# Four layers of graph network on one core: an fp32 transpose and two fp32 helper products move from TensorE to VectorE blocks and DRAM trips

**Trace summary.** One profiled execution on the slowest core, in us unless ns is written; L12 is line 12 of the kernel. 1 busy time (PEld: TensorE's weight loads), 2 busy tenths in 40 slices (PEclk: granted clock), 3 DMA queues, 4 the chain that ended last, 5 costly groups with the idle time before them and its releaser, 6 DMA issues.

```text
span 2307.3 us, 43017 instructions
## 1 busy us (share of the span) xinstructions
PE 2236.8 (97%) x14084; PEld 2001.9 (87%) x14084; DVE 1708.2 (74%) x3673; ACT 1358.1 (59%) x3122; POOL 1055.6 (46%) x1369
## 2 busy tenths in 40 slices
PE   6798999999999999999999999999999999999999
PEld 4587888989889898988989898898988989898898
DVE  5767677786867878687786868778686887868665
ACT  3436465565656556566665656656564665656456
POOL 2144454444445444444445445445444544454453
PEclk9899999999999999999999999999999999999999
DMA  7725143242423324242342424324252333424000
GB/s 169 180 71 100 47 95 83 71 92 59 98 61 79 83 71 93 58 99 67 74 92 61 92 60 97 78 68 91 58 100 61 84 82 73 92 59 95 24 15 19
DMA packets 622243, 181.76 MB, mean 79 GB/s; under 512 B 548607, under 2 KB 587495, under 8 KB 622023
## 3 DMA queue, kind: packets, MB, share of 16 engines
q1 hardware_dynamic: 620871, 177.90, 34.2%
q0 software_dynamic: 480, 1.07, 0.3%
q10 hardware_dynamic: 672, 0.05, 0.0%
HBM read 161.48 MB, written 17.43 MB: 78 GB/s over the span
## 4 chain that ended last, share of the span: by engine, by line
PE 87%; DVE 4%; issue 2%; DMA 2%; POOL 2%; SPq 1%; ACT 1%; ACTq 0%; DVEq 0%; POOLq 0%
PE ps L1103 28%; PE ps L1104 27%; PE ps L1105 27%; PE ps L1215 1%; DVE y L1004 1%; PE ps L1274 1%; PE ps L1266 1%; SPq L554 1%; POOL sq_sum L691 1%; DVE h_lo L1010 1%; PE ps L1171 1%; DVE blocks L957 1%; DMA v_b<-in_L_gnn_b 1%; DVE sq_sum L1074 0%; PE ps L1160 0%
## 5 line engine op out<-in xcount | busy, mean ns | idle before, releaser
L1103 PE MATMUL ps<-adj_hi,h_hi 128*128 128x512 f32 x1536 | 619.1, 403 | 32.3 <-DVE h_lo L1010 30.7
L1105 PE MATMUL ps<-adj_hi,h_lo 128*128 128x512 f32 x1536 | 607.1, 395 | 0.0
L1104 PE MATMUL ps<-adj_lo,h_hi 128*128 128x512 f32 x1536 | 607.0, 395 | 0.0
L691 POOL TENSOR_TENSOR sq_sum<-sq_sum,sq 128x256 f32<-128x256 f32 x384 | 323.6, 843 | 255.5 <-ACT sq L824 239.7
L1103 PEld LDWEIGHTS ps<-adj_hi,h_hi 128*128 128x128 f32 x1536 | 289.8, 189 | 85.7 <-DVE h_lo L1010 36.3
L1105 PEld LDWEIGHTS ps<-adj_hi,h_lo 128*128 128x128 f32 x1536 | 289.0, 188 | 70.4
L1104 PEld LDWEIGHTS ps<-adj_lo,h_hi 128*128 128x128 f32 x1536 | 289.8, 189 | 47.0
L824 ACT ACTIVATE sq<-ps,b_col 128x256 f32<-128x256 f32 x512 | 214.3, 471 | 154.6 <-PE ps L1105 57.3
L1103 PE MATMUL ps<-ac_hi,w_hi 128*128 128x256 f32 x1024 | 289.8, 283 | 4.8 <-DVE ac_lo L1063 4.2
L1103 PE MATMUL ps<-w_hi,act_hi 128*128 128x256 f32 x1024 | 291.3, 285 | 1.6 <-DVE tail L1094 1.6
L1105 PE MATMUL ps<-w_hi,act_lo 128*128 128x256 f32 x1024 | 288.9, 282 | 0.0
(11 more groups left out here) (135 smaller groups left out, 5137.5 us busy)
## 6 DMA issues: line engine op xcount, KB each, us to landing
plain<-in_adj SPq DMA_DIRECT2D x256, 256.0 KB, 2.7
blocks<-in_adj SPq DMA_DIRECT2D x1024, 64.0 KB, 2.3
out_x<-tail SPq DMA_DIRECT2D x64, 256.0 KB, 2.2
x_rows<-in_x SPq DMA_DIRECT2D x16, 512.0 KB, 3.9
x_rows<-in_x SPq DMA_DIRECT2D x16, 384.0 KB
v_w<-in_L_gnn_W SPq DMA_DIRECT2D x10, 512.0 KB, 5.8
stage<-in_L_gnn_W SPq DMA_DIRECT2D x2, 1024.0 KB, 6.2
x_rows<-in_x SPq DMA_DIRECT2D x16, 103.0 KB
```

The costliest lines, as they stand in the source:

```text
L691: nc.gpsimd.tensor_tensor(sq_sum[:, :], sq_sum[:, :], sq[:, q, :], ALU.add).then_inc(sum_ok, 1)
L1103: nc.tensor.matmul(o, w_hi, m_hi, start=start, stop=False, skip_group_check=skip)
L1104: nc.tensor.matmul(o, w_hi, m_lo, start=False, stop=False, skip_group_check=skip)
L1105: return nc.tensor.matmul(o, w_lo, m_hi, start=False, stop=stop, skip_group_check=skip)
```

**Timings so far.**

| what | before |
|---|---|
| median of 3 runs | 2306.59 us |
| the profiled execution's own time | 2309.39 us |
| its span in the trace | 2307.3 us |
| TensorE matmul busy | 2236.8 us (97%) |
| VectorE busy | 1708.2 us (74%) |
| ScalarE busy | 1358.1 us (59%) |
| GpSimd busy | 1055.6 us (46%) |
| mean share of the DMA engines in use, 95 to 2200 us | 0.34 |
| granted TensorE clock, 95 to 2200 us | 1.00 |

**Reference program.**

```python
def _L2_gnn_ref(x, adj, weight, bias):
    adj_norm = adj / (jnp.sum(adj, axis=-1, keepdims=True) + EPS)
    h_neigh = jnp.einsum('bnm,bmf->bnf', adj_norm, x)
    h_concat = jnp.concatenate([x, h_neigh], axis=-1)
    h = jnp.einsum('bnk,ko->bno', h_concat, weight) + bias
    return jax.nn.relu(h)

def _L3_gnn_ref(x, adjacency, epsilon, W1, b1, rms_weight, W2, b2):
    neighbor_sum = jnp.einsum('bnm,bmd->bnd', adjacency, x)
    agg = epsilon * x + neighbor_sum
    h = jnp.einsum('bnd,dh->bnh', agg, W1) + b1
    h = jax.nn.silu(_rmsnorm(h, rms_weight))      # mean square over the 1024 hidden features of a node
    out = jnp.einsum('bnh,hd->bnd', h, W2) + b2
    return out

# each layer L: h = relu(layernorm(x)); x = x + layer_L(h, adj, ...)
```

**Patch.** Layer 2's h goes to DRAM from `y` in rows (`h_store`), comes back in the same way as blocks of the adjacency (`ld` 16 to 19 of each graph) and is turned by VectorE (`turn` 16 to 19); ScalarE takes the ReLU and the high part from there, VectorE the low part. It is no longer multiplied by the degree on GpSimd: the neighbour's half of the product (`w`) is written first, VectorE divides it by the degree and adds the bias in place (`degmul`), and the self half is accumulated on it afterwards (`ws`). The sums of squares are turned in 32 x 32 blocks by VectorE and summed, go to DRAM and come back on every partition (`part_out`, `part_in`), are added up on VectorE, and the factor is spread by another turn of blocks (`rms_rows`). All order tables are new, and some early buffers lie elsewhere. Cut to its core:

```diff
-        ring_of = {("w", 1, 0): 0, ("w", 1, 1): 2, ("ht", 2, 0): 4, ("w", 2, 0): 6, ("ht", 2, 1): 8,
-                   ("w", 2, 1): 10}
+        ring_of = {("w", 1, 0): 0, ("w", 1, 1): 2, ("w", 2, 0): 4, ("w", 2, 1): 6}
...
+                    else:
+                        c, d = divmod(n - 2 * NT, ND)
+                        for pair in (2 * c, 2 * c + 1):
+                            sp.wait_ge(h_out[pair], 16 * (g + 1))
+                        rows = h_rows[c * HALF:(c + 1) * HALF, d * P:(d + 1) * P]
+                    block = rows.rearrange("(f j) (q i) -> q j f i", j=32, i=32)
...
+                elif kind == "h_store":
...
+                    sp.dma_start(h_rows[pair * CH:(pair + 1) * CH, :].rearrange("(t p) d -> p t d", p=P),
+                                 y[:, 2 * pair % TH:2 * pair % TH + 2, :]).then_inc(h_out[pair], 16)
...
+                elif kind == "part_out":
...
+                    sp.dma_start(node_sums, part[:, :]).then_inc(part_out, 16)
+                elif kind == "part_in":
...
+                    for to in range(4):
+                        sp.dma_start(parts[32 * to:32 * to + 32, :, :], node_sums.rearrange("(q i) f -> i q f", i=32)).then_inc(part_in, 16)
...
-                elif kind == "hs":
...
-                    for t in (2 * pair, 2 * pair + 1):
-                        nc.gpsimd.tensor_scalar(hs[:, t % 2, :], y[:, t % TH, :], 0.0, deg[:, 1, t:t + 1],
-                                                ALU.max, ALU.mult).then_inc(hs_ok, 1)
...
-                    nc.scalar.activation(ht_hi[:, d, :], bank(RING[d]), ACT.Copy).then_inc(ht_hi_ok, 1)
+                    nc.scalar.activation(ht_hi[:, d, :], turned[:, n % 2, :], ACT.Relu).then_inc(ht_hi_ok, 1)
...
+                elif kind == "sq_turn":
...
+                    nc.vector.transpose(sq_turned, sq_sum[:, :]).then_inc(sq_turn_ok, 1)
...
+                    nc.vector.reduce_sum(part[:, :], sq_turned.rearrange("p (f j) -> p f j", j=32), axis=AX.X).then_inc(part_ok, 1)
                 elif kind == "msq":
...
-                    nc.vector.tensor_scalar(msq[:, :], bank(hid_of(g, c)[1][0], 2), 1.0 / H, RMS_EPS, ALU.mult, ALU.add).then_inc(msq_ok, 1)
...
+                    nc.vector.reduce_sum(msq[:, :], parts[:, :, :].rearrange("p q f -> p f q"), axis=AX.X).then_inc(total_ok, 1)
...
-                    for q in range(2):
-                        last = nc.vector.tensor_scalar(rms_rows[:, q, :], ident[:, :], 0.0, rms[:, q:q + 1], ALU.mult, ALU.add)
...
+                    nc.vector.transpose(rms_rows[:, :].rearrange("p (f j) -> p f j", j=32),
+                                        rms[:, :].unsqueeze(2).broadcast_to([P, CHB, 32])).then_inc(rms_rows_ok, 1)
...
-                elif kind == "ht":
...
-                            last = nc.tensor.transpose(bank(RING[d])[:, at], hs[:, q, d * P:(d + 1) * P], ident[:, :])
...
-                                three(o, ht_hi[:, d, at], ht_lo[:, d, at], wb_hi[:, d, :], wb_lo[:, d, :], d == 0, False)
-                                last = three(o, pt_hi[:, d, at], pt_lo[:, d, at], wb_hi[:, ND + d, :], wb_lo[:, ND + d, :], False, d == ND - 1)
+                                last = three(o, pt_hi[:, d, at], pt_lo[:, d, at], wb_hi[:, ND + d, :], wb_lo[:, ND + d, :],
+                                             q == 0 and d == 0, False, skip=True)
...
+                elif kind == "ws":
...
+                    pe.wait_ge(scaled_p_ok, upto(g, TH, 2 * c + p + 1))
...
+                            last = three(o, ht_hi[:, d, at], ht_lo[:, d, at], wb_hi[:, d, :], wb_lo[:, d, :], False, d == ND - 1, skip=True)
...
-                        last = nc.tensor.matmul(bank(hid_of(g, c)[1][0])[:, q:q + 1], sq_sum[:, q * P:(q + 1) * P], ones[:, 0:1], start=True, stop=True)
...
-                        last = nc.tensor.matmul(bank(hid_of(g, c)[1][1])[:, q * P:(q + 1) * P], rms_rows[:, q, :], ident[:, :], start=True, stop=True)
```

More of the change, by code:

```diff
@@ L49, in gnn_stack @@
     F0, F1 = SPACES[0][0], SPACES[1][0]
+    CHB = 2 * P // 32
+    h_rows = nc.dram_tensor("h_rows", (N, D), f32, kind="Internal").ap()
+    UNITS = 2 * NT + 2 * ND
+    node_sums = nc.dram_tensor("node_sums", (P, CHB), f32, kind="Internal").ap()
     ctx = ExitStack()
@@ L69, in gnn_stack @@
         epsilon_col, eps_ident = sb("epsilon_col", [P, 1]), sb("eps_ident", [P, P])
-        adj_hi, adj_lo = sb("adj_hi", [P, NT, N], f32r), sb("adj_lo", [P, NT, N], f32r)
+        adj_hi = sb("adj_hi", [P, NT, N], f32r)
+        with ExitStack() as over:
+            sb("before_v_u", [P, NT * N - 2 * D], scope=over)
+            v_u = sb("v_u", [max(nodes * per_tile for nodes, per_tile, _ in SPACES), 2, D], scope=over)
+        adj_lo = sb("adj_lo", [P, NT, N], f32r)
         blocks = sb("blocks", [P, 4, HALF])
@@ L130, in gnn_stack @@
         act_hi, act_lo = sb("act_hi", [P, 2, 2, CH], f32r), sb("act_lo", [P, 2, 2, CH], f32r)
[L131 to L134, removed]
+        sq_turned, rms_rows = sq[:, 0, :], sb("rms_rows", [P, CH])
+        fixed = sb("fixed", [P, 2, P])
+        part, parts = sb("part", [P, CHB]), sb("parts", [P, 4, CHB])
+        msq, rms = sb("msq", [P, CHB]), sb("rms", [P, CHB])
         def f(view):
@@ L173, in gnn_stack @@
         y_ok, h_hi_ok, h_ok = sem("y_ok"), sem("h_hi_ok"), sem("h_ok")
-        hs_ok = sem("hs_ok")
+        scaled_p_ok, ws_mm, h_out = sem("scaled_p_ok"), sem("ws_mm"), [sem(f"h_out{p}") for p in range(NT // 2)]
         agg_mm = sem("agg_mm")
@@ L186, in gnn_stack @@
         sum_ok = sem("sum_ok")
-        col_mm, msq_ok, rms_ok, rms_rows_ok, bcast_mm = (sem(n) for n in ("col_mm", "msq_ok", "rms_ok", "rms_rows_ok", "bcast_mm"))
+        sq_turn_ok, part_ok, part_out, part_in = sem("sq_turn_ok"), sem("part_ok"), sem("part_out"), sem("part_in")
+        total_ok, msq_ok, rms_ok, rms_rows_ok = sem("total_ok"), sem("msq_ok"), sem("rms_ok"), sem("rms_rows_ok")
         scaled_ok = sem("scaled_ok")
@@ L192, in gnn_stack @@
         X_DMAS = 2
-        RING_USES = 12
+        RING_USES = 8
         PAIRS = NH // 2
@@ L241, in gnn_stack @@
-                sum.0.3@-1 rms.0@-1 tail.5@-1 xb.0@-2 tail.6@-1 tail.7@-1 xb.1@-2 sum.1.0@-1 sum.1.1@-1 rstd.1.1@-2 sum.1.2@-1
+                rms.3@0 fsum.6@-1 fsum.7@-1 sum.0.0@-1 sum.0.1@-1 sum.0.2@-1 sum.0.3@-1 tail.4@-1 rstd.1.0@-2 xb.0@-2
+                tail.5@-1 rms.0@-1 xb.1@-2 sum.1.0@-1 tail.6@-1 tail.7@-1 xb.2@-2 xb.3@-2 sum.1.1@-1 rstd.1.1@-2 sum.1.2@-1
+                sum.1.3@-1 rms.1@-1 rstd.2.0@-2 sum.2.0@-1 xb.4@-2 sum.2.1@-1 xb.5@-2 fsum.0@-2 xb.6@-2 sum.2.2@-1 fsum.1@-2
+                sum.2.3@-1 xb.7@-2 rstd.2.1@-2 rms.2@-1 fsum.2@-2 sum.3.0@-1 rstd.3.0@-2 fsum.3@-2 sum.3.1@-1 sum.3.2@-1
@@ L242, in gnn_stack @@
+                sum.3.3@-1 fsum.4@-2 tail.0@-2 tail.1@-2 fsum.5@-2 tail.2@-2 rstd.3.1@-2 tail.3@-2
             """,
             "act": """
-                pt_hi.3.0.1@0 act_hi.3.1@1 adj_hi.4@-1 fix_hi.6@0 silu.3.2@1 act_hi.3.2@1 sq.0.0@0 hid.0.0@0 sq.0.1@0
-                hid.0.1@0 adj_hi.5@-1 fix_hi.7@0 silu.3.3@1 adj_hi.6@-1 sq.0.2@0 act_hi.3.3@1 pt_hi.3.1.0@0 hid.0.2@0
-                adj_hi.7@-1 sq.0.3@0 adj_hi.8@-1 rowsum.10@-1 hid.0.3@0 h_hi.1.0@-1 adj_hi.9@-1 h_hi.1.1@-1 h_hi.1.2@-1
@@ L284, in gnn_stack @@
+                ht_lo.0.1@-2 pt_lo.2.0.0@-2 deg@-2 scale.2.1@-1 pt_lo.2.0.1@-2
             """,
             "pe": """
[L286 to L289, removed]
@@ L324, in gnn_stack @@
-                rstd.1.0@2 tail.5@1 sum.0.2@1 sum.0.3@1 rms.0@1 tail.6@1 xb.0@2 tail.7@1 xb.1@2 rstd.1.1@2 sum.1.0@1 sum.1.1@1
-                sum.1.2@1
+                vrs.0@0 vrs.1@0 vpow.0@0 vvectors@0 vb2@0 vpow.1@0 vectors@0 rstd.1.0@0 prepare@0 xb.0@0 xb.1@0 xb.2@0
+                rstd.1.1@0 xb.3@0 rstd.2.0@0 fsum.0@0 xb.4@0 fsum.1@0 xb.5@0 xb.6@0 xb.7@0 rstd.2.1@0 fsum.2@0 fsum.3@0
+                rstd.3.0@0 fsum.4@0 tail.0@0 tail.1@0 fsum.5@0 tail.2@0 tail.3@0 rstd.3.1@0 tail.4@0 tail.5@0 tail.6@0
@@ new lines, in gnn_stack @@
+                fsum.6@0 tail.7@0 fsum.7@0 sum.0.0@0 rstd.1.0@1 sum.0.1@0 xb.0@1 sum.0.2@0 sum.0.3@0 rstd.1.1@1 xb.1@1 xb.2@1
+                sum.1.0@0 rms.0@0 sum.1.1@0 sum.1.2@0 xb.3@1 sum.1.3@0 rms.1@0 xb.4@1 sum.2.0@0 rstd.2.0@1 xb.5@1 fsum.0@1
+                xb.6@1 xb.7@1 fsum.1@1 sum.2.1@0 sum.2.2@0 sum.2.3@0 rstd.2.1@1 rms.2@0 fsum.2@1 sum.3.0@0 rstd.3.0@1 fsum.3@1
+                sum.3.1@0 fsum.4@1 sum.3.2@0 fsum.5@1 sum.3.3@0 tail.0@1 fsum.6@1 tail.1@1 tail.2@1 tail.3@1 rstd.3.1@1
@@ new lines, in gnn_stack @@
+                rms.3@0 sum.0.0@1 fsum.7@1 sum.0.1@1 rstd.1.0@2 sum.0.2@1 sum.0.3@1 xb.0@2 xb.1@2 xb.2@2 tail.4@1 rms.0@1
+                tail.5@1 tail.6@1 tail.7@1 sum.1.0@1 xb.3@2 rstd.1.1@2 sum.1.1@1 xb.4@2 xb.5@2 sum.1.2@1 sum.1.3@1 rms.1@1
+                sum.2.0@1 rstd.2.0@2 xb.6@2 sum.2.1@1 sum.2.2@1 xb.7@2 sum.2.3@1 rstd.2.1@2 sum.3.0@1 fsum.0@2 rms.2@1
+                fsum.1@2 fsum.2@2 fsum.3@2 rstd.3.0@2 sum.3.1@1 sum.3.2@1 tail.0@2 tail.1@2 sum.3.3@1 tail.2@2 tail.3@2
```

(98 more changed lines are left out.)

478 lines of the change are left out of this document (238 added, 240 removed).

**Effect.** The edit saved 1.7% of the run time.

The kernel after takes 2268.6 us (median of 4 runs, 2264.15 to 2270.97), the kernel before 2306.9 us measured beside it: a ratio of 0.9829 with an interval of 0.9811 to 0.9848, or 38 us less. The change makes the kernel 1.7% faster, which is clear of the spread of the runs but small.

A forecast was written before the change was run, and what follows sets the result against it. TensorE was taken to set the time, busy 2236.8 of 2307.3 us. 2306.6 - 83 + 18 gave about 2241 us; with idle time perhaps won back by new orders, the likeliest was 2235 us, range 2205 to 2270.

The forecast's parts named there:

- the sum: Whole kernel: 2306.6 less 83 us for fp32 blocks plus 18 us of exposed waits, about 2241 us.
- the step that was right: TensorE, mid-kernel: it sets the time, so 192 fp32 blocks leaving it at 0.43 us each save about 83 us.
- The step that failed: Trips through DRAM, some 2.3 us each way: covered by the aggregations in all graphs but the last.
- the strongest way to a slower end: In-order VectorE and SyncE queues: TensorE idle 6 us more in each of 16 graphs, about 2325 us; slower 0.07.
- 2 to 3 us each as exposed, 10 us: Last graph: four chunks each wait for a trip out and in through DRAM, 10 us together.
- the self product's wait for the division: Between the two halves: self product waits for VectorE's division, about 0.5 us in each of 16 graphs, 8 us.
- new orders may win back some idle time: TensorE, which has 70 us of idle time: new orders may recover some; likeliest time put at 2235 us.
- VectorE's share: VectorE's busy share: rises from 74% to about 80% of a shorter span, and it stays the lesser engine.

**Why the prediction was half right.**

It forecast 2235 us (2205 to 2270); the kernel takes 2268.6 us. The gain is there, but it is 38 us and not 72. That the time lies inside the range, by 1.4 us, is owed to the width of the range: two losses that the sum did not have took back half of the gain. With the node sums' trip left out and the last graph in its old order the kernel took 2231.0 us, close to the forecast, though that kernel leaves out part of the sums.

The main cause of the measured gain is the step that was right: TensorE bounded the kernel, and the fp32 blocks that left it were worth their time. The sum put one at 0.43 us, 83 us for 192. Between the first and the last aggregation TensorE's busy time fell by 80.8 us, of which 4.2 us is work that only moved behind the last aggregation (three steps of the last graph's MLP); the 76.6 us that remain are 0.41 us for each of 186 blocks, or 0.43 us with the 3 us added that a lower clock took back. The size was right too. With 192 such blocks put back alone, with nobody waiting for them, the kernel took 2316.7 us, 48.1 more; the blocks were busy for 0.41 us each there too, but 26 us of them fell into TensorE's waits.

The step that failed was that the trips through DRAM "are covered by the aggregations in all graphs but the last". VectorE works through one list in order. Where the adding up of the node sums (the sums of squares that go through DRAM) stood in it before the loads had landed, all that came behind stood too (46.3 us in 17 waits between the first and the last aggregation, 52.9 in 19 in all), among it the low part of h with which TensorE begins a layer: TensorE's wait for it rose from 16.3 to 28.4 us, and was 20.9 without the trip. TensorE's idle time between the first and last aggregation rose from 27.4 to 40.4 us, and 13.6 us ran at the lower clock, against 6.8. With the node sums' trip through DRAM left out the kernel took 2246.7 us, 21.9 less; of the 24.9 us between the two profiled executions 19.0 came back before the last aggregation ended, 12.2 of idle time and 6.8 of lower clock. With the transfers issued but not waited for it took 2257.3 us, so roughly half of the cost is VectorE's wait and half comes with the transfers; which part of them was not settled.

The prediction had named this path as the strongest way to a slower end: in-order queues that hold work behind the trips, at 6 us more of idle time in each graph and about 2325 us. Its own terms add up to more, 2241 and 96 or about 2337 us. The path was the right one and its size was far too large: between the first and the last aggregation idle time rose by 13.0 us, 0.8 us a graph. The forecast had it as a rival to the gain, where it was a part of the outcome that belonged in the sum.

The second miss is the last graph, for which the sum had only the trips, "2 to 3 us each as exposed, 10 us". From the last aggregation to the end the kernel takes 74.7 us, where it took 44.7. The trips came out near their term, with some luck: with the last graph in its old order they cost 12.8 us there (62.6 us with the trips, 49.8 without), for three chunks at 4.3 us where the sum had four at 2 to 3, as the first chunk's trip falls before the last aggregation ends. What had no term is the order. The new tables give the last graph none of its own, so that its second chunk's sums are turned 13.2 us after the last aggregation; in the kernel before those sums reached TensorE 1.7 us after it:

```profile
2264.30 0.50 PE L1266 MATMUL ps<-ones,sq_sum 128*128 128x1 f32 x4
```

The order costs 12.1 us of this stretch (74.7 to 62.6), of which 4.2 are the moved work, and 5.1 us remain with neither, whose cause stays open. The two losses overlap: laying the last graph in the old order alone gave 4.3 us, leaving out the trip alone 21.9, both together 37.6. The lower clock in this stretch (0.82 on the mean) looked like a third cause and is none: with TensorE kept busy there by useless products the clock was 0.98 and the time 2269.5 us.

Two smaller terms were wrong as well. The 8 us that the sum had for the self product's wait for the division stand in no row: TensorE has no wait for the division in the kernel after. And "new orders may win back some idle time" went the other way. VectorE's share was well sized, 78% for a forecast of about 80%, but a share says little: it was the place of one wait in its queue that cost, not its load.

So the account of the profiled executions is: 76.6 us from the blocks, net of the lower clock, 2.1 from the stretch up to the first aggregation, and 4.2 moved behind the last one; back go 13.0 of idle time between the two and 30.0 behind the last. That is 39.9 us less, for a measured 39.8.

The Trainium skill, page "DMA: Bandwidth & Descriptors", section "Anatomy of one DMA — SWDGE (gpsimd) path", puts a fixed cost of about 2 us on a transfer of that path, whatever its size. No run here tells that figure apart, as the sums' trips go by SyncE's queue. On that queue the 4 KB store and loads of the sums land after 1.5 and 1.8 us in the median and 64 KB of adjacency after 2.5, so a sixteenth of the bytes still takes more than half of the time.

**What to carry to other kernels.**

Work taken off the bounding engine is worth its time only as far as the engines that feed it don't stand still for the replacement: a wait put into an in-order queue is paid by everything behind it, so look for the position of the wait and for what the bounding engine takes from that queue, not for the busy share. A round trip through DRAM, even of 4 KB, wants other work between its issue and its use in the queues that wait for it. A rival that a prediction names may be a part of the outcome: price it into the sum. The last unit of a pipeline may need its own order (15.6 us here, once the trip was gone), and a lower clock beside idle time may be its consequence: fill the idle time before blaming the clock.

**What the runs showed of the hardware.**

- GpSimd's power on 8 columns takes twice as long as on 2: 1685 ns for 128x8 in the kernel after, 829 ns for 128x2 before. This adds 0.9 us to the chain of each chunk, and 54.8 us to GpSimd in all.
- VectorE's scaling of 128x512 did not become quicker with its factor in SBUF in place of PSUM: 777 ns on the mean after (190.9 us for 248), 672 ns before. The eight that write the last graph's blocks took 685 and 681 ns, so the place of the factor alone is not shown to matter; what slowed the others stays open.
- One wait of 3.31 us came with 6.80 us at a granted clock of 0.51, which began within the wait: the products' distance went from 0.23 to 0.43 us.
